# Second low-rank product in five matmuls through a stacked high and low tile, and other places for ScalarE's weight roundings

**Trace summary.** One profiled execution on the slowest core, in us unless ns is written; L12 is line 12 of the kernel. 1 busy time (PEld: TensorE's weight loads), 2 busy tenths in 40 slices (PEclk: granted clock), 3 DMA queues, 4 the chain that ended last, 5 costly groups with the idle time before them and its releaser, 6 DMA issues.

```text
span 1373.6 us, 25369 instructions
## 1 busy us (share of the span) xinstructions
PE 1294.1 (94%) x6528; PEld 881.8 (64%) x6528; DVE 943.5 (69%) x2301; ACT 698.8 (51%) x1187; POOL 743.9 (54%) x787
## 2 busy tenths in 40 slices
PE   6996999589999999999999999999999999989997
PEld 5785888256666666666666666666666666656664
DVE  6884777556766677677667766776677767656655
ACT  4554555155545555555455555554555455544452
POOL 1433222256665555655566566655655566657773
PEclk9998999699999999999999999999999999999999
DMA  5886222333323332332233333323323332334442
GB/s 184 265 242 194 65 77 63 86 83 96 88 83 100 99 96 90 103 99 88 81 99 101 97 97 95 96 89 98 99 81 97 99 100 86 99 98 133 160 153 94
DMA packets 109482, 149.59 MB, mean 109 GB/s; under 512 B 18912, under 2 KB 56928, under 8 KB 108192
## 3 DMA queue, kind: packets, MB, share of 16 engines
q1 hardware_dynamic: 109344, 148.00, 35.8%
HBM read 109.40 MB, written 38.14 MB: 107 GB/s over the span
## 4 chain that ended last, share of the span: by engine, by line
PE 65%; DVE 4%; issue 4%; ACT 4%; DMA 2%; SPq 1%; POOL 1%; DVEq 0%; ACTq 0%; POOLq 0%
PE expert_gu L1483 8%; PE expert_gu L84 6%; PE expert_gu L86 5%; PE expert_gu L85 5%; PE y_ps L1559 5%; PE score_ps L1540 5%; PE low_ps L84 4%; PE low_ps L86 4%; PE low_ps L85 4%; PE expert_out L84 4%; PE expert_out L86 4%; PE expert_out L85 4%; PE max_ps L1525 3%; PE y_ps L1525 2%; DMA piece_raw<-r_scr 1%
## 5 line engine op out<-in xcount | busy, mean ns | idle before, releaser
L1439 POOL TENSOR_TENSOR h<-h,scalar_rep 128x512 f32<-128x512 f32 (+1 forms) x128 | 165.4, 1292 | 366.1 <-DVE h L1198 308.1
L1306 ACT ACTIVATE prob<-score_ps 128x512 f32<-128x512 f32 x256 | 152.9, 597 | 335.0 <-PE score_ps L1540 333.1
L1130 DVE CUSTOM_DVE_ANT_0 max_ps<-max_ps,causal_bf 128x384 f32<-128x384 f32 (+3 forms) x357 | 169.6, 475 | 116.3 <-PE max_ps L1525 114.5
L84 PE MATMUL expert_gu<-x_hi,expert_w 128*128 128x512 f32 x384 | 187.3, 488 | 2.7 <-issue 2.7
L1382 POOL TENSOR_TENSOR eh_lo<-h,eh_hi 128x512 fp32r<-128x512 f32 (+1 forms) x128 | 161.4, 1282 | 16.4 <-ACT eh_hi L1255 13.3
L86 PE MATMUL expert_gu<-x_hi,expert_w 128*128 128x512 f32 x384 | 152.1, 396 | 0.0
L85 PE MATMUL expert_gu<-x_lo,expert_w 128*128 128x512 f32 x384 | 151.9, 396 | 0.0
L1540 PE MATMUL score_ps<-q_stack,k_stack 99*128 99x512 bf16 (+3 forms) x512 | 124.2, 303 | 7.2 <-ACT prob L1309 2.7
L1525 PE MATMUL max_ps<-k_stack,q_stack 96*128 96x384 bf16 (+3 forms) x357 | 108.8, 305 | 14.3 <-DVE row_max L1130 12.8
L84 PE MATMUL expert_out<-eh_hi,expert_w 128*128 128x512 f32 x256 | 111.6, 436 | 8.0 <-DVE eh_lo L1089 7.3
L1525 PEld LDWEIGHTS max_ps<-k_stack,q_stack 96*128 96x128 bf16 x357 | 34.7, 97 | 121.9 <-DVE row_max L1130 62.7
(11 more groups left out here) (209 smaller groups left out, 3194.0 us busy)
## 6 DMA issues: line engine op xcount, KB each, us to landing
soft_rep<-sw_scr SPq DMA_DIRECT2D x128, 128.0 KB
scalar_rep<-sw_scr SPq DMA_DIRECT2D x64, 256.0 KB, 3.5
qk_scr<-qk_split SPq DMA_DIRECT2D x64, 192.0 KB, 3.1
v_scr<-v_tok SPq DMA_DIRECT2D x8, 1024.0 KB, 4.0
v_stack<-v_scr SPq DMA_DIRECT2D x32, 256.0 KB, 3.2
y_scr<-low SPq DMA_DIRECT2D x32, 256.0 KB, 2.1
q_stack<-qk_scr SPq DMA_DIRECT2D x64, 96.0 KB
k_stack<-qk_scr SPq DMA_DIRECT2D x64, 96.0 KB
```

What stands on the lines that cost most here:

```text
L84: nc.tensor.matmul(out, w_hi, x_hi, start=start, stop=False)
L1130: nc.vector.tensor_tensor_reduce(out=bank[:, 0:wd], in0=bank[:, 0:wd], in1=g["causal_bf"][:, TT - wd:TT], scale=1.0, scalar=NEG, op0=ALU.a ...
L1306: nc.scalar.activation(o, s_ps[:], ACT.Exp, scale=SCALE).then_inc(exped, 1)
L1439: nc.gpsimd.tensor_tensor(h[c][rows], h[c][rows], srep[rows], ALU.mult).then_inc(scaled, 1)
```

**Starting point.**

- median of 3 runs: 1374.2 us (1373.99 to 1377.9)
- profiled execution: 1375.37 us, span 1373.6 us, granted TensorE clock 0.981
- TensorE matmul busy: 1294.1 us, 94%
- VectorE busy: 943.5 us, 69%
- ScalarE busy: 698.8 us, 51%
- GpSimd busy: 743.9 us, 54%

**Reference program.**

```python
def _fused_linear(x, W, qa, qb, scale, w):
    out = x @ W.T
    a = jnp.einsum('th,krh->tkr', x, qa)
    b = jnp.einsum('tkr,khr->tkh', a, qb)
    mix = jnp.einsum('tkh,tk->th', b, w)
    return out + scale[None, :] * mix
...
def expert(muW, gW, gqa, gqb, gs, uW, uqa, uqb, us, dW, dqa, dqb, ds, w):
    xe = x + w @ muW.T
    gate = jax.nn.silu(_fused_linear(xe, gW, gqa, gqb, gs, w))
    up = _fused_linear(xe, uW, uqa, uqb, us, w)
    return _fused_linear(gate * up, dW, dqa, dqb, ds, w)
```

**Change tried.** Two things are done at once. (1) In the second low-rank product, the 48 rows of h1's low part are also written by GpSimd into rows 64 to 111 of the tile of the high part, and the same rows of the weights hold `down_qa` again; one matmul with the high weights covers high and low data together, so this product has five matmuls in place of six. The output product still uses the separate low tile and waits for it by itself. GpSimd has one subtraction of 48 x 512 more in each step, and a wait ahead of the one after it. (2) ScalarE's roundings of the next expert's weights (pieces 0 and 1, pieces 2 and 3, piece 4) stood at the ends of steps 1, 4 and 6. They now stand after "x2b" of step 2, after "x2b" of step 4, and after "O0" of step 6.

```diff
--- before.py
+++ after.py
@@ -891,7 +891,7 @@
         CAT_PARTS = ((slice(64, 96), slice(SL + P, SL + 3 * P), slice(P, 3 * P)),
                      (slice(96, P), slice(SL, SL + P), slice(0, P)),
                      (slice(0, 64), slice(SL + 3 * P, SL + 4 * P), slice(3 * P, 4 * P)))
-        ROUND_AT = [(), (0, 1), (), (), (2, 3), (), (4,), ()]
+        ROUND_AT = {(2, "x2b"): (0, 1), (4, "x2b"): (2, 3), (6, "O0"): (4,)}
         SPLIT_AT = [(), (), (0, 1), (), (), (3,), (), (4,)]
         m_turned_out, m_rest = s_ps[0:HQ * BLK, 0:P], s_ps[0:HQ * BLK, P:2 * P]
 
@@ -1308,6 +1308,11 @@
                             o = prob[:, 2 * pair:2 * pair + 2, 1024:P_W]
                             nc.scalar.activation(o, s_ps[:].rearrange("p (h t) -> p h t", h=2), ACT.Exp, scale=SCALE).then_inc(exped, 1)
 
+                    def round_pieces(at):
+                        if not last:
+                            for p in ROUND_AT.get((t, at), ()):
+                                round_piece(e + 1, 1 - ws, p)
+
                     if first:
                         round_low(0)
                     attend("x0a")
@@ -1322,6 +1327,7 @@
                         act.wait_ge(wo_in, 16)
                         nc.scalar.activation(wo_hi, wo_raw, ACT.Copy).then_inc(wo_rounded, 1)
                     attend("x2b")
+                    round_pieces("x2b")
                     if last and t >= 1:
                         if t == 1:
                             act.wait_ge(wo_split, 1)
@@ -1330,13 +1336,14 @@
                     if not first:
                         round_low2(n - 1)
                     act.wait_ge(gu_done, 3 * n + 1)
-                    reached(act, h_ready, 2 * n)
+                    reached(act, h_ready, 3 * n)
 
                     nc.scalar.activation(h[0][:], gu_ps[0][:], ACT.Tanh, scale=0.5).then_inc(gated, 1)
                     act.wait_ge(gu_done, 3 * n + 3)
                     reached(act, low2_ready, n)
                     nc.scalar.activation(h[1][0:IR], gu_ps[2][0:IR], ACT.Tanh, scale=0.5).then_inc(gated, 1)
                     attend("O0")
+                    round_pieces("O0")
                     if t == 2 and not last:
 
                         reached(act, out_done, 2 * 8 * e)
@@ -1345,9 +1352,6 @@
                     if not (last and t == B - 1):
                         round_low(n + 1)
                     attend("O1")
-                    if not last:
-                        for p in ROUND_AT[t]:
-                            round_piece(e + 1, 1 - ws, p)
 
                 round_piece(0, 0, 0)
                 round_piece(0, 0, 1)
@@ -1379,6 +1383,10 @@
                 def rest_h(n):
                     for c, rows in HALVES:
                         pool.wait_ge(h_rounded, 2 * n + c + 1)
+                        if c == 1:
+                            pool.wait_ge(h_ready, 3 * n + 1)
+                            nc.gpsimd.tensor_tensor(h_hi[c][IRP:IRP + IR], h[c][rows], h_hi[c][rows].bitcast(F32), ALU.subtract).then_inc(h_ready, 1)
+                            pool.wait_ge(h_ready, 3 * n + 2)
                         nc.gpsimd.tensor_tensor(h_lo[c][rows], h[c][rows], h_hi[c][rows].bitcast(F32), ALU.subtract).then_inc(h_ready, 1)
 
                 def split_output_weights():
@@ -1496,15 +1504,17 @@
                     add(2, S_LO(4), up_cat, True).then_inc(gu_done, 1)
 
                 def low_rank2(n, ws, weights_out):
-                    pe.wait_ge(h_ready, 2 * n + 2)
+                    pe.wait_ge(h_ready, 3 * n + 2)
                     pe.wait_ge(weighted, weights_out)
-                    for c in range(2):
-                        last = three_passes(nc, low_ps[:], w[ws][:, WDS(c, 0)], w[ws][:, lo(WDS(c, 0))], h_hi[c][:], h_lo[c][:], c == 0, c == 1)
-                    last.then_inc(low2_done, 1)
+                    three_passes(nc, low_ps[:], w[ws][:, WDS(0, 0)], w[ws][:, lo(WDS(0, 0))], h_hi[0][:], h_lo[0][:], True, False)
+
+                    nc.tensor.matmul(low_ps[:], w[ws][:, WDS(1, 0)], h_hi[1][:], start=False, stop=False)
+                    nc.tensor.matmul(low_ps[:], w[ws][:, lo(WDS(1, 0))], h_hi[1][:], start=False, stop=True).then_inc(low2_done, 1)
 
                 def out(n, ws, m):
                     reached(pe, added, 2 * n + m)
                     three_passes(nc, out_ps[:], w[ws][:, WDS(0, 1 + m)], w[ws][:, lo(WDS(0, 1 + m))], h_hi[0][:], h_lo[0][:], True, False)
+                    pe.wait_ge(h_ready, 3 * n + 3)
                     pe.wait_ge(low2_ready, n + 1)
                     three_passes(nc, out_ps[:], w[ws][:, WDS(1, 1 + m)], w[ws][:, lo(WDS(1, 1 + m))], h_hi[1][:], h_lo[1][:],
                                  False, True).then_inc(out_done, 1)
@@ -1727,7 +1737,8 @@
         ws = np.concatenate([ws, ws], 0)
         dw, da = k["down_W"][f].T, k["down_qa"][f].reshape(K * R, I).T
         inner = np.concatenate([z(I, 64), da, dw], 1)
-        wd = np.concatenate([inner, z(64 - IR, 3 * P), np.concatenate([z(64, P), qb[2]], 1)], 0)
+        again = np.concatenate([inner[P:, 0:P], z(64 - IR, P)], 0)
+        wd = np.concatenate([inner, z(64 - IR, 3 * P), np.concatenate([again, qb[2]], 1)], 0)
         mu = k["mask_up_W"][f]
         mu = np.concatenate([mu, mu, mu], 1)
         spread = np.concatenate([pad(mu, 64), pad(mu, 32), pad(mu, 32)], 1)
```

**Estimate beforehand.** TensorE was taken to set the pace in the loop: 14.7 us of matmul less 4.6 us lost at VectorE leaves about 10 us, plus 2.5 us from the roundings, 12.5 us in sum; forecast 1361.7 us, range 1356 to 1368.5 us.

**Outcome.** The kernel now needs 0.63% less time.

The changed kernel takes 1367.68 us (median of 6 runs, 1363.1 to 1370.48); before takes 1375.96 us in 6 runs beside it. The ratio is 0.9937, 95% interval 0.9923 to 0.9951: 8 to 9 us faster (by the interval 6.7 to 10.6 us), where 12.5 us were forecast. The profiled execution took 1365.21 us, its span is 1363.5 us.

What follows compares the result with a forecast made beforehand.

Steps and rivals of the forecast that it cites:

- The price of 0.23 us: In each of 64 steps, one 512-column matmul less saves 0.23 us, the distance between starts; 14.7 us in all.
- The part lost to VectorE: At L2, behind the product, 20 waits for VectorE's row maxima only lengthen: 20 times 0.23 us, 4.6 us lost.
- The roundings: At step 4's end, two roundings precede an exponential TensorE awaits 0.38 us, once per expert; moving them gains 2.5 us.
- The step that failed: GpSimd's added subtraction, about 1.3 us per step, fits: 0.7 us room at the low-rank product, third wanted over 3 us later.
- The strongest way to the other side: In most steps late GpSimd holds TensorE 0.35 us against 0.23 us saved, about 1382 us; chance of slower 0.03.

**Why the prediction came close and where it was off.**

**The time.** Forecast were 1361.7 us, between 1356 and 1368.5, and faster with 0.9. Measured are 1367.7 us: faster, inside the range by 0.8 us, with two thirds of the forecast gain (8.3 of 12.5 us). The forecast gain lies outside the measured interval of 6.7 to 10.6 us. That the time fell into the range is in part luck: of the pieces below, three were not in the sum, and two of them took away about as much as the third brought.

**Main cause of the gain: one 512-column matmul less in each of 64 steps.** With the old rounding places the five-matmul form alone, GpSimd's added subtraction included, was 5.1 us faster than before (1370.3 against 1375.4 us). The price of 0.23 us, the distance between starts and not the duration of 0.39 us, was right: six of the eight kinds of step became 0.13 to 0.28 us shorter in the changed kernel, 0.21 us on average, which is about 1 us less than forecast over the whole loop.

**The part lost to VectorE.** I took 4.6 us off, for 20 waits for row maxima. As a count over all steps that was too much; it is mainly one step of eight, the one in which VectorE also scales a weight piece. There the stretch from one attention matmul to the next is set by VectorE (2.85 us before), and the saved 0.23 us was lost in each of seven experts, 1.6 us. With the added subtraction moved out of the way the stretch took 2.85 us again, with a matmul less in it.

**The roundings.** I counted 2.5 us for taking two of them away ahead of an exponential. With only the places changed the kernel was 2.5 us faster (1372.9 against 1375.4 us; by the interval 1.1 to 4.5 us), 0.33 us in each step 5. This term was right.

**The step that failed: GpSimd's added subtraction was put at nothing, since there is room of 0.7 us before TensorE wants the second and over 3 us before it wants the third.** TensorE indeed did not wait for it in the loop. It cost through VectorE. In step 6 the third subtraction ran over VectorE's scaling (two inputs in SBUF), which took 0.86 to 0.95 us instead of 0.42 in six of seven experts; a copy and a row maximum stand behind it, and TensorE's wait for that grew from 0.30 to 1.05 us. The stretch became 0.44 to 0.53 us longer, 2.9 us over these six. (Step 6 as a whole became 0.68 us longer; in the seventh, expert 4, VectorE waited 0.75 us for the DMA of the piece instead, and the step took 17.9 us.) With the third subtraction made to wait for the scaling, the scaling took 0.42 us, TensorE waited 0.54 us, step 6 fell by 0.45 us, and the kernel took 1365.0 us (0.9908 of before; the change as made has 0.9937). This is the largest piece of the shortfall that the runs show: 3.2 us by the steps of the traces, 2.7 us by the medians, whose intervals overlap a little. The Trainium skill, GPSIMD Engine Reference, section 1 (Specifications), says that GpSimd's SBUF interfaces are shared with VectorE and contend with VectorE instructions that have two SBUF inputs. The traces agree: 0.42 us alone, up to 0.95 us under one subtraction, while VectorE's multiplication of a PSUM bank by an SBUF tile took 0.69 us in every step before and after, whether or not GpSimd worked beside it.

**A second price at the end.** In the last step GpSimd also normalises the attention output. From VectorE's last multiplication by the router weights to its first product of gate and up in that step it took 13.91 us before, 15.09 us after and 13.67 us with the third subtraction left out: 1.2 to 1.4 us. All three kernels with the third subtraction have 15.05 to 15.09 us, all five without it 13.67 to 13.91 us. In the timeline of ScalarE and TensorE after, the first rounding of y waits 1.83 us for GpSimd (0.84 us before, and not for GpSimd), and TensorE waits in its turn:

```profile
1330.54 0.63 ACT L1290 ACTIVATE yn_hi<-y_packed 128x512 fp32r<-128x512 f32 x1 [1.83 <-POOL y_packed L1399]
...
1334.40 0.47 PE L84 MATMUL expert_out<-eh_hi,expert_w 128*128 128x512 f32 x1 [0.95 <-DVE eh_lo L1089]
```

**A gain that was not forecast.** Step 5 became 0.92 us shorter; the matmul and the roundings account for 0.23 + 0.33 us. The rest, 0.36 us, is VectorE's split of a weight piece (its low part is made from two SBUF inputs). GpSimd's unbroken run of subtractions and masks held it to 2.30 us before; after it took 1.14 us, since the added subtraction came with waits. With the third subtraction left out and its waits too the split took 2.45 us, step 5 15.65 us, and the kernel 1367.2 us, within 0.5 us of the time with it: what step 6 and the end gave back, step 5 lost for the most part. With one wait put back in its place the split took 1.0 us, step 5 15.06 us, and the kernel 1364.0 us (0.9908 of before). So the added subtraction had a price of about 4.5 us (2.9 to 3.2 in the steps 6 and 1.4 at the end), and its waits brought 0.59 us in each step 5 (15.65 against 15.06 us), 4.1 us over seven experts. The net of nearly nothing, which the forecast had, is luck.

**The strongest way to the other side,** GpSimd being late for TensorE in most steps, did not happen: no wait of TensorE for GpSimd's low parts stands among those of the loop. With the five matmuls and the old rounding places there was one, of 0.57 us, in expert 3.

What stays open: why a wait before the second subtraction helps as well as one behind it, and what TensorE's idle time ahead of a gate and up matmul in the first steps of experts 3 and 5 is, 1.3 to 1.4 us before and after but 2.5 to 2.9 us in the kernels without the third subtraction. Single events blur a comparison of two spans by 1 to 2 us: the first step of the loop took 15.03 us before and 12.78 us after, but 15.1 to 15.25 us in three of the other kernels and 12.6 to 12.9 us in three, and from the last output matmul to the end it took 11.9 us before and 13.3 us after, where the last matmuls ran at the lower clock. The medians and the table of steps are the surer evidence.

**What to carry to other kernels.**

Work moved to an engine with idle time is not free: list what runs beside it, above all VectorE instructions with two SBUF inputs under GpSimd instructions, and ask whether a wait of the busiest engine stands behind them. Take distances per step, from one recurring instruction to the next, over all repetitions: two effects that cancel in the total (here a gain of 0.6 us in step 5 against a loss of 0.5 us in step 6) show there at once. A wait on an engine's own last result can be worth more than it costs: with one such wait in an unbroken run of GpSimd this kernel took 1364.0 us, without it 1367.2 us.

**What the runs showed of the hardware.**

A VectorE instruction of 64 x 256 with two SBUF inputs took 0.41 to 0.42 us undisturbed, 0.85 to 0.95 us when it began under the last of GpSimd's subtractions in a run, and 2.28 to 2.47 us when it began under the second of two subtractions that four masks followed without a gap; it ended 0.27 to 0.33 us after the GpSimd instruction that held it. GpSimd's own subtractions stayed at 1.28 to 1.35 us. Waits of GpSimd on its own result, which left gaps of 0.1 to 0.3 us, brought the 2.45 us down to 1.0 to 1.27 us.

TensorE's spacing at the end of the span went from 0.23 to 0.43 us for 512 columns after it had stood idle: its granted clock was 1.00 from 1347 to 1350 us (2.4 GHz) and 0.50 from 1354 to 1359 us (1.2 GHz). It does not happen each time: with the third subtraction left out and a wait behind the second, the same matmuls came after as long an idle time at a spacing of 0.23 to 0.24 us. The timeline of PE after, once it had waited for VectorE:

```profile
1350.19 0.39 PE L86 MATMUL expert_out<-eh_hi,expert_w 128*128 128x512 f32 x1
1354.16 0.77 PE L84 MATMUL max_ps<-yn_hi,wo_hi 128*128 128x512 f32 x1 [3.58 <-DVE yn_lo L1228]
1354.72 0.63 PE L85 MATMUL max_ps<-yn_lo,wo_hi 128*128 128x512 f32 x1
1355.15 0.63 PE L86 MATMUL max_ps<-yn_hi,wo_lo 128*128 128x512 f32 x1
```
